# Second attention of a graph block: the source score as a 129th column of the Wh product

## The chip, the cores and the metric

The kernel runs on one core of a Trainium2 chip. The metric is the device time of one execution in microseconds (us); lower is better. TensorE (PE) multiplies matrices into PSUM, an accumulator memory of 8 banks; VectorE (DVE), ScalarE (ACT) and GpSimd (POOL) work element by element; SyncE (SP) issues DMAs. The engines run side by side and wait for each other by semaphores. Each engine takes its own instructions in order.

## The reference

The input is x (128 graphs, 128 nodes, 128 features) with an adjacency matrix for each graph. Four layers follow one another, each added onto x: an attention with a bilinear score, a linear layer, a second attention, and a mixture of experts. Only the second attention is touched:

```python
Wh = einsum('bnf,fo->bno', h, W)                 # h = layernorm(x)
src = Wh @ a[:F_out, 0]
dst = Wh @ a[F_out:, 0]
e = leaky_relu(src[:, :, None] + dst[:, None, :], negative_slope=0.2)
scores = where(adj > 0, e, -9e15)
attention = softmax(scores, axis=2)
h_prime = einsum('bij,bjo->bio', attention, Wh)
return relu(h_prime)
```

The score of row i and column j is src of i plus dst of j: src is one number a row, dst one number a column.

## The kernel before, in words

x stays in SBUF for the whole run. The 128 graphs are worked through in 32 groups of four; a graph fills 128 partitions and 128 columns, a group 512 columns. The stages are separate blocks; `make_weights` prepares the weights, `layer1` is the second attention.

In `layer1` each engine runs through numbered frames (`step(f)`), and a stage with lag n handles group "frame minus n"; `f.live(n)` says that there is such a group. The order inside a frame is written out by hand and is each engine's queue order. A group g goes through it like this:

- VectorE computes mean and variance of each row (`statistics`, L272) and the reciprocal root in 14 small steps (`Rstd.step`, L125 to L142), for two groups at once; the steps are laid between other work by `chain(...)`. The same steps carry the statistics of x after the layer, for the experts.
- GpSimd makes z, the normalised x (L291). TensorE transposes it (L284), ScalarE copies it to zT (L856).
- TensorE forms the scores in PSUM (bank S, two of them): L815 multiplies zT by dst_w, a weight whose 128 columns are all the same, which puts dst of the column into each row; four matmuls at L818 add src of the row by multiplying zT of a graph with src_w, again with 128 equal columns. L824 forms Wh with four matmuls into one bank, and ScalarE copies it to `xv` (L887).
- VectorE adds the mask (0 or a large number; the signs are turned, so that a minimum takes the place of a maximum) and takes the row minimum in one instruction per graph (L932, result t_s and nmin), then forms nmax (L938) and l_s (L940), the leaky relu of 512 columns.
- ScalarE takes the exponential (L299, result p_s), TensorE transposes it (L284), ScalarE copies it to pT (L873), TensorE multiplies with Wh (L833, bank O, two of them), ScalarE applies relu and the row scale (L865, h_s), VectorE adds it to x (L948).
- TensorE also sums the normalised rows of x after the layer for the experts' router (L842, one column a graph, bank MEAN).

ScalarE's frame has the order: zT copy, h_s of lag 4, pT of lag 3, exponential of lag 2, Wh copy of lag 1. TensorE's: transposes of z and of p_s (lag 3), scores and Wh (lag 1), product O (lag 3), sums (lag 8). An f32 matmul of this kernel shows as two passes, so that four matmuls show as eight instructions.

Of the kernel before, what the change touches and what calls it, by code (L numbers as in the profile page):

```python
# [23 lines left out]
GRP = 4  # L24
# [127 lines left out]
def make_weights(nc, m, a):  # L152

    with ExitStack() as ctx:  # L154
# [70 lines left out]
        @block.vector  # L225
        def _(v):
            chain = m.small
            n = [0]

            def mark(i):  # L230
                n[0] += 1
                i.then_inc(chain, 1)

            def settle():

                v.wait_ge(chain, n[0])

            v.wait_ge(s_in, N_IN)
            mark(v.memset(zero, 0.0))
            settle()  # L240
            for to, j, scale in ((a1b, 0, 1.0 / D), (a2b, 1, 1.0 / D), (asb, 2, -1.0), (adb, 3, -1.0)):
                mark(v.tensor_scalar(to, zero, vecs[:, j:j + 1], scale, ALU.add, ALU.mult))
            mark(v.tensor_scalar(m.bias_less[:, :], bias_row, 1.0, None, ALU.subtract))
            mark(v.memset(m.xv[:, :, :, 2 * D:], 1.0))
            mark(v.memset(m.ones[:, :], 1.0))
            v.wait_ge(s_pe, 1)
            mark(v.tensor_copy(wcT, bank(0, D)))
            mark(v.tensor_copy(a12T, bank(1, D)))
            mark(v.tensor_copy(wfT, bank(2, D)))
            mark(v.tensor_copy(wc1T, bank(3, D)))  # L250
            settle()
            v.sem_inc(s_dve, 1)
            mark(v.tensor_copy(m.w12[:, :], bk[:, 4, 0:2 * D]))
            mark(v.tensor_copy(m.wc[:, :], bank(5, D)))
            mark(v.tensor_scalar(m.wr[:, :], bank(6, EXPERTS), 1.0 / P, None, ALU.mult))
            v.wait_ge(s_pe, 2)
            mark(v.tensor_tensor(b_s, bank(0, D), a2b, ALU.add))
            settle()
            v.sem_inc(s_dve, 1)
            mark(v.tensor_copy(m.wf[:, :], bank(1, D)))  # L260
            mark(v.tensor_copy(m.src_w[:, :], bank(2, D)))
            mark(v.tensor_copy(m.dst_w[:, :], bank(3, D)))
            v.wait_ge(s_pe, 3)

            mark(v.tensor_scalar(m.m_w[:, :], bank(4, D), -1.0, None, ALU.mult))
            settle()
# [470 lines left out]
def layer1(nc, m):  # L737


    with ExitStack() as ctx:  # L740
# [13 lines left out]
        pt_done, pT_copied = sem("pt_done"), sem("pT_copied")  # L754
        o_done, rden_done, h_done = sem("o_done"), sem("rden_done"), sem("h_done")
        x_done, mean_done = sem("x_done"), sem("mean_done")
        mean_copied = sem("mean_copied")
        both = m.both
        rstd = Rstd(nc, both, rstd_done)
        bk = m.banks  # L760
        T_B, PT_B, WH_B, S_B, MEAN_B, O_B = 0, 1, 2, 3, 5, 6
        block = ctx.enter_context(nc.Block())

        @block.sync
# [31 lines left out]
        def _(pe):  # L796
            def step(f):
# [12 lines left out]
                if f.live(1):  # L810
                    s, q = f.group(1), f.slot(1, 2)
                    pe.wait_ge(zT_copied, s + 1)
                    if f.past(1, 2):
                        pe.wait_ge(s_read, GRP * (s - 1))
                    pe.matmul(bk[:, S_B + q, :], m.dst_w[:, :], m.zT[:, q, :], start=True, stop=False)  # L815
                    for j in range(GRP):
                        c = slice(j * D, (j + 1) * D)
                        i = pe.matmul(bk[:, S_B + q, c], m.zT[:, q, c], m.src_w[:, :], start=False, stop=j == GRP - 1)  # L818
                    i.then_inc(s_done, 1)
                    if f.past(1, 1):  # L820
                        pe.wait_ge(wh_copied, s)
                    for j in range(GRP):
                        c = slice(j * D, (j + 1) * D)
                        i = pe.matmul(bk[:, WH_B, c], m.zT[:, q, c], m.wc[:, :], start=True, stop=True)  # L824
                    i.then_inc(wh_done, 1)
                if f.live(3):
                    s, q, k = f.group(3), f.slot(3, 2), f.slot(3, 4)
                    pe.wait_ge(pT_copied, s + 1)
                    if f.past(3, 2):
                        pe.wait_ge(h_done, s - 1)  # L830
                    for j in range(GRP):
                        c = slice(j * D, (j + 1) * D)
                        i = pe.matmul(bk[:, O_B + q, c], m.pT[:, q, c], m.xv[:, k, j, D:2 * D],  # L833
                                      start=True, stop=True)
                    i.then_inc(o_done, 1)
                if f.live(8):
                    s, k = f.group(8), f.slot(8, 4)
                    pe.wait_ge(x_copied[k], 16 * (f.it - 1))
                    p = f.pair(8 + f.k % 2)
                    pe.wait_ge(rstd_done, (p + BEHIND + 1) * Rstd.STEPS)  # L840
                    for j in range(GRP):
                        i = pe.matmul(bk[:, MEAN_B, bass.ds(s * GRP + j, 1)], m.x_copy[:, k, j * D:(j + 1) * D],  # L842
                                      before_and_after(both.rstd, p, 1, GRP * (f.k % 2) + j, 1), start=True, stop=True)
                    i.then_inc(mean_done, 1)

# [3 lines left out]
        def _(act):  # L849
            def step(f):  # L850
# [6 lines left out]
                if f.live(4):  # L857
                    s, q = f.group(4), f.slot(4, 2)
                    act.wait_ge(o_done, s + 1)
                    act.wait_ge(rden_done, s + 1)  # L860
                    if f.past(4, 2):
                        act.wait_ge(x_done, s - 1)
                    for j in range(GRP):
                        c = slice(j * D, (j + 1) * D)
                        i = act.activation(m.h_s[:, q, c], bk[:, O_B + q, c], ACT.Relu,  # L865
                                           scale=m.rden[:, q, j:j + 1])
                    i.then_inc(h_done, 1)
                if f.live(3):
# [13 lines left out]
                if f.live(1):  # L882
                    s, k = f.group(1), f.slot(1, 4)
                    act.wait_ge(wh_done, s + 1)
                    if f.past(1, 4):
                        act.wait_ge(o_done, s - 3)
                    act.copy(m.xv[:, k, :, D:2 * D], by_graph(bk[:, WH_B, :])).then_inc(wh_copied, 1)  # L887

            run_frames(act, step, 4, 4)

# [1 line left out]
        def _(v):  # L892
            def step(f):
# [29 lines left out]
                if f.live(5):  # L923
# [6 lines left out]
                    for j in range(GRP):  # L930
# [2 lines left out]
                                               ALU.add, ALU.min, m.nmin[:, q, j:j + 1]).then_inc(s_read, 1)  # L933
                        chain(first + 1 + j)
                    v.wait_ge(s_read, GRP * (s + 1))
                    if f.past(5, 2):
                        v.wait_ge(p_ready, s - 1)
                    v.scalar_tensor_tensor(m.nmax[:, q, :], m.nmin[:, q, :], SLOPE, m.nmin[:, q, :], ALU.mult, ALU.min)\  # L938
# [19 lines left out]

            run_frames(v, step, 2 * BEHIND + 1, 4)
            v.wait_ge(mean_done, NG)  # L960
            v.tensor_copy(m.node_sums[:, :], bk[:, MEAN_B, 0:GRAPHS]).then_inc(mean_copied, 1)
            v.wait_ge(mean_copied, 1)


# [392 lines left out]
def kernel_program(nc, a, out):  # L1357
    with ExitStack() as ctx:
# [25 lines left out]
        m.ones = sb("ones", [P, D])  # L1384
        m.one_row = sb("one_row", [1, 2 * D])
        m.m_w = sb("m_w", [P, D])
        m.wf, m.wc = sb("wf", [P, D]), sb("wc", [P, D])
        m.src_w, m.dst_w = sb("src_w", [P, D]), sb("dst_w", [P, D])
        m.gamma, m.beta = sb("gamma", [P, D]), sb("beta", [P, D])
        m.w12 = sb("w12", [P, 2 * D])  # L1390
        m.wr = sb("wr", [P, EXPERTS])
# [78 lines left out]
```

## Time and profile before

| | us |
|---|---|
| median of 3 runs | 766.84 |
| lowest, highest | 762.3, 767.92 |
| the profiled execution | 765.15 |
| its span, first to last instruction | 762.9 |
| TensorE busy (matmul) | 674.0 |
| VectorE busy | 643.3 |
| ScalarE busy | 477.8 |
| GpSimd busy | 350.7 |

Busy times are averages over all stages. The second attention's loop lies between about 285 and 468 us of the span, so the views below are cut to it. The ends of matmuls are modelled, so a row of busy TensorE can hold waits; the distance between the starts of equal instructions in two groups is the safer measure of its pace.

### The profile page before, as it was taken

To read this page: it belongs to the slowest core of one execution; us is meant where nothing else is said; L and a number is where in the kernel's file an instruction comes from. 1 tells how busy PE (TensorE), PEld (TensorE's weight loads), DVE (VectorE), ACT (ScalarE), POOL (GpSimd) and SP (SyncE) were. 2 spreads that over 40 slices of the span, in tenths; PEclk is the share of its full clock that TensorE was granted. 3 is DMA by queue.
4 is the path that set the end of the run, shared out by engine and by line. 5 is a ranking of instruction groups with operands and counts; after the bars stand their busy time and mean duration, and the time that the engine had idled before them with its cause. 6 is when DMAs were issued, how large, how long until landed. Compare 5 with 4: busy or idle time off the path is not lost. (4 is left out here: it accounts for less than half of the span.)

```text
span 762.9 us, 20208 instructions
## 1 busy us (share of the span) xinstructions
PE 674.0 (88%) x5049; PEld 616.4 (81%) x5050; DVE 643.3 (84%) x2571; ACT 477.8 (63%) x1191; POOL 350.7 (46%) x548
## 2 busy tenths in 40 slices
PE   4799999999939878999999995799999999999990
PEld 3588878788739877889899885699999988898990
DVE  2889999999969979988888775366998988888997
ACT  0278878888868754977778780235656545555553
POOL 0356665666346435443434301235465644555542
PEclk9899999999988998999999995699999999999996
DMA  6664334221200001221212210233445444333523
GB/s 200 187 196 130 104 107 133 67 71 43 70 1 1 0 0 50 71 84 64 82 62 82 89 56 28 73 112 100 137 125 143 141 122 119 110 123 110 147 88 97
DMA packets 90920, 71.02 MB, mean 93 GB/s; under 512 B 6508, under 2 KB 82038, under 8 KB 90742
## 3 DMA queue, kind: packets, MB, share of 16 engines
q1 hardware_dynamic: 89844, 70.22, 29.5%
q10 hardware_dynamic: 1026, 0.27, 0.2%
q8 instruction: 15, 0.25, 0.1%
q14 instruction: 35, 0.29, 0.1%
HBM read 28.98 MB, written 8.45 MB: 49 GB/s over the span
## 5 line engine op out<-in xcount | busy, mean ns | idle before, releaser
L291 POOL TENSOR_SCALAR sb_z<-sb_X,sb_rstd_both,sb_shift_both 128x128 f32<-128x128 f32 x256 | 124.2, 500 | 126.7 <-PE banks L284 47.8
L1192 PE MATMUL banks<-sb_zT,sb_MASK 128*128 128x128 f32 x1024 | 138.0, 278 | 9.9 <-DVE sb_MASK L1284 9.8
L1266 ACT ACTIVATE sb_uT<-banks 128x512 f32<-128x512 f32 x128 | 76.5, 597 | 100.7 <-PE banks L1192 100.4
L1205 PE MATMUL banks<-sb_w2x,sb_uT 128*128 x1024 | 136.5, 276 | 0.7 <-DVE sb_MASK L1319 0.2
L1192 PEld LDWEIGHTS banks<-sb_zT,sb_MASK 128*128 128x128 f32 x1024 | 126.1, 194 | 12.2 <-issue 10.7
L1205 PEld LDWEIGHTS banks<-sb_w2x,sb_uT 128*128 128x128 f32 x1024 | 124.7, 192 | 2.4 <-issue 1.8
L1167 POOL TENSOR_TENSOR sb_xv<-sb_z,sb_e_s 128x512 f32<-128x512 f32 x32 | 41.1, 1283 | 133.0 <-issue 105.3
L299 ACT ACTIVATE sb_p_s<-sb_l_s,sb_nmax 128x128 f32<-128x128 f32 x256 | 91.5, 409 | 6.3 <-DVE sb_l_s L556 3.9
L291 POOL TENSOR_SCALAR sb_z<-sb_X,sb_rstd,sb_shift 128x128 f32<-128x128 f32 x128 | 73.8, 590 | 34.6 <-DVE sb_shift L142 31.3
L408 POOL TENSOR_TENSOR sb_X<-sb_X,sb_e_s 128x512 f32<-128x512 f32 x32 | 43.5, 1358 | 73.5 <-ACT sb_e_s L507 73.5
L284 PE MATMUL banks<-sb_consts,sb_z 128*128 128x128 f32 x384 | 60.7, 282 | 9.3 <-POOL sb_z L291 7.3
L436 PEld LDWEIGHTS banks<-sb_w,sb_zT 128*128 128x128 f32 x256 | 49.3, 192 | 21.0 <-issue 15.6
L1328 DVE SCALAR_TENSOR_TENSOR sb_t_s<-banks,sb_weight,sb_xv 128x128 f32<-128x128 f32 x128 | 44.0, 343 | 25.9 <-PE banks L1205 25.1
L1246 ACT ACTIVATE sb_xv<-sb_MASK,sb_shift,sb_rstd 128x128 f32<-128x128 f32 x128 | 57.9, 484 | 12.6 <-DVE sb_shift L142 12.5
L1284 DVE COPY sb_MASK<-sb_w1x 128x256 f32 x132 | 51.4, 452 | 15.0 <-issue 9.9
L436 PE MATMUL banks<-sb_w,sb_zT 128*128 128x256 f32 x256 | 61.2, 382 | 0.0
L284 PEld LDWEIGHTS banks<-sb_consts,sb_z 128*128 128x128 f32 x384 | 47.0, 149 | 10.9 <-issue 5.5
L316 DVE BATCH_NORM_STATS2 sb_all_stats<-sb_X 128x6 f32<-128x256 f32 (+1 forms) x128 | 51.2, 418 | 1.2 <-PEq L154 0.6
L932 DVE CUSTOM_DVE_ANT_0 sb_t_s<-banks,sb_mask 128x128 f32<-128x128 f32 x128 | 36.3, 284 | 17.0 <-PE banks L818 14.8
L454 PE MATMUL banks<-sb_xv,sb_pT 128*128 128x129 f32 x256 | 35.9, 283 | 14.2 <-DVE sb_h_s L587 13.7
L1173 POOL TENSOR_TENSOR sb_x_copy<-sb_X,sb_shift_beta 128x512 f32<-128x512 f32 x32 | 42.1, 1317 | 12.3 <-DVE sb_adj_in L1348 12.3
L818 PEld LDWEIGHTS banks<-sb_src_w,sb_zT 128*128 128x128 f32 x256 | 34.5, 196 | 15.9 <-issue 15.9
(194 smaller groups left out, 1572.7 us busy)
## 6 DMA issues: line engine op xcount, KB each, us to landing
sb_MASK<-sb_w1x SPq DMA_DIRECT2D x124, 128.0 KB, 2.0
sb_X<-in_x SPq DMA_DIRECT2D x32, 256.0 KB, 3.1
sb_adj_in<-in_adj SPq DMA_DIRECT2D x32, 256.0 KB, 3.3
sb_x_copy<-sb_X SPq DMA_DIRECT2D x32, 256.0 KB, 2.3
sb_e_s<-d_b SPq DMA_DIRECT2D x32, 256.0 KB, 3.5
out_x<-sb_adj_in SPq DMA_DIRECT2D x32, 256.0 KB, 2.3
sb_MASK<-sb_mask SPq DMA_DIRECT2D x32, 128.0 KB, 2.9
sb_mask<-sb_MASK SPq DMA_DIRECT2D x32, 128.0 KB, 2.0
```

What stands on the lines that cost most here:

```text
L284: i = pe.transpose(to[:, j * D:(j + 1) * D], of[:, j * D:(j + 1) * D], ident)
L291: i = pool.tensor_scalar(z[:, j * D:(j + 1) * D], m.X[:, bass.ds(s * W + j * D, D)], rstd[:, j:j + 1], shift[:, j:j + 1], ALU.mult, ALU.add)
L299: i = act.activation(m.p_s[:, q, j * D:(j + 1) * D], m.l_s[:, q, j * D:(j + 1) * D], ACT.Exp, bias=m.nmax[:, q, j:j + 1], scale=-1.0, accu ...
L316: v.bn_stats(m.all_stats[:, bass.ds(s * GRP + j, 2), :].rearrange("p a b -> p (a b)"), m.X[:, bass.ds(s * W + j * D, 2 * D)].rearrange("p ...
L408: pool.tensor_tensor(grp(m.X, s), grp(m.X, s), m.e_s[:, q, :], ALU.add).then_inc(ex_done, 1)
L436: i = pe.matmul(bk[:, XV_B + j // 2, (j % 2) * 2 * D:(j % 2 + 1) * 2 * D], m.zT[:, q, j * D:(j + 1) * D], m.w12[:, :], start=True, stop=True)
L1192: i = pe.matmul(bk[:, H_B + j % 2, n * P:(n + 1) * P], m.w1_top[:, q, TOPK * j + n // CH, (n % CH) * P:(n % CH + 1) * P], m.zT[:, q, j * D ...
L1205: i = pe.matmul(bk[:, Y_B + j, n * D:(n + 1) * D], m.g_s[:, j % 2, (n * CH + c) * P:(n * CH + c + 1) * P], w2[:, bass.ds(e[n] + c * D, D)] ...
L1246: act.activation(m.f_s[:, k, c], m.o_s[:, k, c], ACT.Identity, bias=m.shift[:, r, GRP * odd + j:GRP * odd + j + 1], scale=m.rstd[:, r, GRP ...
L1266: act.activation(m.g_s[:, j % 2, :], bk[:, H_B + j % 2, :], ACT.Gelu).then_inc(g_ready, 1)
L1284: i = v.tensor_copy(m.w1_top[:, q, n, :], w1[:, bass.ds(e[n], FF)])
L1328: v.scalar_tensor_tensor(m.y_s[:, j, :], bk[:, Y_B + j, 0:D], m.weight[:, bass.ds(s * (GRP * TOPK) + TOPK * j, 1)], m.r_s[:, k, c], ALU.mu ...
```

## The change

The source score is no longer put into the scores by TensorE. The weight `src_w` is dropped, and its first column becomes column 128 of `wc`, the weight of Wh (128x129 now). The four matmuls at L824 thus give Wh and, in a 129th column, src of each row. They write into two banks instead of one, two graphs each. ScalarE's copy carries 4x129 columns into `xv`, whose last column was there already. The four matmuls of L818 are gone, 128 in all, 256 with their two passes.

VectorE, behind its four row minima, waits for ScalarE's copy of the same group, adds src as a per-row scalar to each graph's 128 columns of t_s (four tensor_scalar), adds the four src columns to nmin, waits for these five, and goes on to nmax and l_s.

The banks: S moves from 3, 4 to 4, 5; Wh takes 2, 3; MEAN moves from 5 to 6; O has bank 7 alone instead of 6, 7, and the product O of a group waits for the relu of the group before it, not of the one before that.

```diff
-            mark(v.tensor_copy(m.src_w[:, :], bank(2, D)))
+            mark(v.tensor_copy(m.wc[:, D:D + 1], bank(2, D)[:, 0:1]))
...
-        T_B, PT_B, WH_B, S_B, MEAN_B, O_B = 0, 1, 2, 3, 5, 6
+        T_B, PT_B, WH_B, S_B, MEAN_B, O_B = 0, 1, 2, 4, 6, 7
+        MEAN, O = bk[:, MEAN_B, 0:GRAPHS], bk[:, O_B, :]
+        wh_src = bk[:, WH_B:WH_B + 2, 0:2 * (D + 1)].rearrange("p b (j n) -> p b j n", j=2)
...
-                    pe.matmul(bk[:, S_B + q, :], m.dst_w[:, :], m.zT[:, q, :], start=True, stop=False)
-                    for j in range(GRP):
-                        c = slice(j * D, (j + 1) * D)
-                        i = pe.matmul(bk[:, S_B + q, c], m.zT[:, q, c], m.src_w[:, :], start=False, stop=j == GRP - 1)
-                    i.then_inc(s_done, 1)
+                    pe.matmul(bk[:, S_B + q, :], m.dst_w[:, :], m.zT[:, q, :], start=True, stop=True).then_inc(s_done, 1)
                     if f.past(1, 1):
                         pe.wait_ge(wh_copied, s)
                     for j in range(GRP):
-                        c = slice(j * D, (j + 1) * D)
-                        i = pe.matmul(bk[:, WH_B, c], m.zT[:, q, c], m.wc[:, :], start=True, stop=True)
+                        i = pe.matmul(wh_src[:, j // 2, j % 2, :], m.zT[:, q, j * D:(j + 1) * D], m.wc[:, :],
+                                      start=True, stop=True)
                     i.then_inc(wh_done, 1)
...
-                    if f.past(3, 2):
-                        pe.wait_ge(h_done, s - 1)
+                    if f.past(3, 1):
+                        pe.wait_ge(h_done, s)
...
-                    act.copy(m.xv[:, k, :, D:2 * D], by_graph(bk[:, WH_B, :])).then_inc(wh_copied, 1)
+                    act.copy(m.xv[:, k, :, D:].rearrange("p (b j) n -> p b j n", b=2), wh_src).then_inc(wh_copied, 1)
...
                     v.wait_ge(s_read, GRP * (s + 1))
+                    v.wait_ge(wh_copied, s + 1)
+                    for j in range(GRP):
+                        c = slice(j * D, (j + 1) * D)
+                        v.tensor_scalar(m.t_s[:, q, c], m.t_s[:, q, c], m.xv[:, k, j, 2 * D:], None, ALU.add)\
+                         .then_inc(src_added, 1)
+                    v.tensor_tensor(m.nmin[:, q, :], m.nmin[:, q, :], m.xv[:, k, :, 2 * D:].rearrange("p j a -> p (j a)"),
+                                    ALU.add).then_inc(src_added, 1)
+                    v.wait_ge(src_added, (GRP + 1) * (s + 1))
```

On VectorE, one group inside the loop of the second attention before, from its last row minimum to the first row minimum of the next group (the line numbers are those of the kernel before):

```order
L932 ISA sb_t_s,sb_nmin<-banks,sb_mask 128x128
L932 ISA sb_nmin 128x1
L136 TENSOR_TENSOR sb_rt_both<-sb_rt_both,sb_nhv_both 128x16
L938 SCALAR_TENSOR_TENSOR sb_nmax<-sb_nmin 128x4
L940 SCALAR_TENSOR_TENSOR sb_l_s<-sb_t_s 128x512
L138 SCALAR_TENSOR_TENSOR sb_ra_both<-sb_rt_both,sb_seed_both 128x16
L948 TENSOR_TENSOR sb_X<-sb_X,sb_h_s 128x512
```

The same place now (line numbers of the changed kernel, in which L932, L938, L940 and L948 have become L931, L945, L947 and L955):

```order
L931 ISA sb_t_s,sb_nmin<-banks,sb_mask 128x128
L931 ISA sb_nmin 128x1
L136 TENSOR_TENSOR sb_rt_both<-sb_rt_both,sb_nhv_both 128x16
L938 TENSOR_SCALAR sb_t_s<-sb_t_s,sb_xv 128x128 x4
L940 TENSOR_TENSOR sb_nmin<-sb_nmin,sb_xv 128x4
L945 SCALAR_TENSOR_TENSOR sb_nmax<-sb_nmin 128x4
L947 SCALAR_TENSOR_TENSOR sb_l_s<-sb_t_s 128x512
L138 SCALAR_TENSOR_TENSOR sb_ra_both<-sb_rt_both,sb_seed_both 128x16
L955 TENSOR_TENSOR sb_X<-sb_X,sb_h_s 128x512
```

Five instructions stand between the row minima and nmax that were not there; nothing else on VectorE's queue has moved.

## Rows read from the trace of the kernel before

**Rows 1.** Table by stretches: busy us (instructions) of each engine, granted clock, DMA.
```profile
core 0: us, PE busy (x) PEld busy (x) DVE busy (x) ACT busy (x) POOL busy (x), PEclk, DMA share, GB/s
...
340.00:430.00 90.00, 90.00 (x722) 81.87 (x721) 76.31 (x397) 70.52 (x258) 35.14 (x68) 1.00 0.21 75
...
450.00:468.00 18.00, 14.67 (x94) 14.00 (x93) 12.62 (x61) 6.36 (x23) 0.00 (x0) 0.72 0.15 58
490.00:740.00 250.00, 241.18 (x2118) 237.59 (x2116) 214.07 (x681) 135.29 (x265) 130.86 (x179) 1.00 0.39 120
```

**Rows 2.** Timeline, PE, one group: start us, duration us, engine, line, operation.
```profile
384.29 1.02 PE L815 MATMUL banks<-sb_zT,sb_dst_w 128*128 128x512 f32 x2
...
385.15 1.05 PE L818 MATMUL banks<-sb_src_w,sb_zT 128*128 128x128 f32 x8
...
386.04 1.06 PE L824 MATMUL banks<-sb_wc,sb_zT 128*128 128x128 f32 x8
...
389.54 1.02 PE L815 MATMUL banks<-sb_zT,sb_dst_w 128*128 128x512 f32 x2
```

**Rows 3.** List of waits, 285 to 470 us: waited us in total, times, longest.
```profile
DVE sb_t_s L932 <- PE banks L818: 14.8, 14, 2.3
```

**Rows 4.** Timeline, VectorE: first row minima of groups, statistics; idle time before in brackets.
```profile
319.44 0.29 DVE L932 CUSTOM_DVE_ANT_0 sb_t_s<-banks,sb_mask 128x128 f32<-128x128 f32 x1
...
322.33 2.75 DVE L272 BATCH_NORM_STATS2 sb_stats_both<-sb_X 128x6 f32<-128x256 f32 x8
...
325.65 0.29 DVE L932 CUSTOM_DVE_ANT_0 sb_t_s<-banks,sb_mask 128x128 f32<-128x128 f32 x1
...
328.80 0.29 DVE L932 CUSTOM_DVE_ANT_0 sb_t_s<-banks,sb_mask 128x128 f32<-128x128 f32 x1
...
381.17 0.29 DVE L932 CUSTOM_DVE_ANT_0 sb_t_s<-banks,sb_mask 128x128 f32<-128x128 f32 x1 [0.89 <-PE banks L818]
...
391.75 0.29 DVE L932 CUSTOM_DVE_ANT_0 sb_t_s<-banks,sb_mask 128x128 f32<-128x128 f32 x1 [0.86 <-PE banks L818]
```

**Rows 5.** Timeline, VectorE: from the last row minimum of a group to l_s.
```profile
388.91 0.08 DVE L932 DVE_READ_ACCUMULATOR2_ANT sb_nmin<- 128x1 f32 x1
...
389.02 0.16 DVE L938 SCALAR_TENSOR_TENSOR sb_nmax<-sb_nmin 128x4 f32<-128x4 f32 x1
389.11 0.68 DVE L940 SCALAR_TENSOR_TENSOR sb_l_s<-sb_t_s 128x512 f32<-128x512 f32 x1
```

**Rows 6.** Timeline, VectorE, setup: four additions of a per-row scalar, and the next.
```profile
9.34 0.87 DVE L242 TENSOR_SCALAR sb_h_s<-sb_e_s 128x128 f32<-128x128 f32 x4
10.13 0.21 DVE L243 TENSOR_SCALAR sb_bias_less<-sb_e_s 1x128 f32<-1x128 f32 x1
```

**Rows 7.** Timeline, VectorE, behind the loop: small steps that depend on each other.
```profile
461.49 0.17 DVE L127 TENSOR_SCALAR sb_nhv_both<-sb_stats_both 128x8 f32<-128x8 f32 x1
461.70 0.17 DVE L129 TENSOR_SCALAR sb_seed_both<-sb_var_both 128x8 int32<-128x8 int32 x1
```

**Rows 8.** Timeline, a filling frame: l_s, exponential, Wh copy.
```profile
296.09 0.68 DVE L940 SCALAR_TENSOR_TENSOR sb_l_s<-sb_t_s 128x512 f32<-128x512 f32 x1
...
296.81 0.40 ACT L299 ACTIVATE sb_p_s<-sb_l_s,sb_nmax 128x128 f32<-128x128 f32 x1 [1.00 <-DVE sb_l_s L940]
...
298.36 0.56 ACT L887 COPY sb_xv<-banks 128x512 f32<-128x512 f32 x1
```

**Rows 9.** Timeline, start of the loop: GpSimd's z and VectorE's small steps.
```profile
285.30 3.48 POOL L291 TENSOR_SCALAR sb_z<-sb_X,sb_rstd_both,sb_shift_both 128x128 f32<-128x128 f32 x8 [7.81 <-POOLq L606]
...
287.11 0.40 DVE L127 TENSOR_SCALAR sb_nhv_both<-sb_stats_both 128x8 f32<-128x8 f32 x1
...
287.54 0.40 DVE L129 TENSOR_SCALAR sb_seed_both<-sb_var_both 128x8 int32<-128x8 int32 x1
...
289.02 0.17 DVE L134 TENSOR_TENSOR sb_rt_both<-sb_ra_both 128x8 f32<-128x8 f32 x1
```

**Rows 10.** Timeline, expert stage: VectorE's copies and GpSimd's additions.
```profile
605.55 3.06 DVE L1284 COPY sb_MASK<-sb_w1x 128x256 f32 x4 [0.72 <-issue]
605.84 1.33 POOL L1167 TENSOR_TENSOR sb_xv<-sb_z,sb_e_s 128x512 f32<-128x512 f32 x1 [3.05 <-issue]
```

More of the change, by code:

```diff
@@ L253, in _ @@
             mark(v.tensor_copy(m.w12[:, :], bk[:, 4, 0:2 * D]))
-            mark(v.tensor_copy(m.wc[:, :], bank(5, D)))
+            mark(v.tensor_copy(m.wc[:, 0:D], bank(5, D)))
             mark(v.tensor_scalar(m.wr[:, :], bank(6, EXPERTS), 1.0 / P, None, ALU.mult))
@@ L756, in layer1 @@
         x_done, mean_done = sem("x_done"), sem("mean_done")
+        src_added = sem("src_added")
         mean_copied = sem("mean_copied")
@@ L828, in step @@
                     pe.wait_ge(pT_copied, s + 1)
-                    if f.past(3, 2):
-                        pe.wait_ge(h_done, s - 1)
+                    if f.past(3, 1):
+                        pe.wait_ge(h_done, s)
                     for j in range(GRP):
                         c = slice(j * D, (j + 1) * D)
-                        i = pe.matmul(bk[:, O_B + q, c], m.pT[:, q, c], m.xv[:, k, j, D:2 * D],
+                        i = pe.matmul(O[:, c], m.pT[:, q, c], m.xv[:, k, j, D:2 * D],
                                       start=True, stop=True)
@@ L841, in step @@
                     for j in range(GRP):
-                        i = pe.matmul(bk[:, MEAN_B, bass.ds(s * GRP + j, 1)], m.x_copy[:, k, j * D:(j + 1) * D],
+                        i = pe.matmul(MEAN[:, bass.ds(s * GRP + j, 1)], m.x_copy[:, k, j * D:(j + 1) * D],
                                       before_and_after(both.rstd, p, 1, GRP * (f.k % 2) + j, 1), start=True, stop=True)
@@ L864, in step @@
                         c = slice(j * D, (j + 1) * D)
-                        i = act.activation(m.h_s[:, q, c], bk[:, O_B + q, c], ACT.Relu,
+                        i = act.activation(m.h_s[:, q, c], O[:, c], ACT.Relu,
                                            scale=m.rden[:, q, j:j + 1])
@@ L960, in _ @@
             v.wait_ge(mean_done, NG)
-            v.tensor_copy(m.node_sums[:, :], bk[:, MEAN_B, 0:GRAPHS]).then_inc(mean_copied, 1)
+            v.tensor_copy(m.node_sums[:, :], MEAN).then_inc(mean_copied, 1)
             v.wait_ge(mean_copied, 1)
@@ L1386, in kernel_program @@
         m.m_w = sb("m_w", [P, D])
-        m.wf, m.wc = sb("wf", [P, D]), sb("wc", [P, D])
-        m.src_w, m.dst_w = sb("src_w", [P, D]), sb("dst_w", [P, D])
+        m.wf, m.wc = sb("wf", [P, D]), sb("wc", [P, D + 1])
+        m.dst_w = sb("dst_w", [P, D])
         m.gamma, m.beta = sb("gamma", [P, D]), sb("beta", [P, D])
```

## The prediction

> **What bounds the kernel now.** I read the table by stretches first, to find the second attention's loop (285 to 468 us) and see who is full in it; then the timeline of one group of four graphs; then the list of waits; last the timeline of VectorE (DVE). The profiled execution took 765.15 us (span 762.9), 1.7 below the median of the runs shown, 766.84. The sum is made against 765.15.
>
> TensorE (PE) shows as busy all of the time from 340 to 430 us, at a granted clock of 1.00 [rows 1]. A full PE row can hide a wait, so I took its pace from the timeline. One group goes from the S product at 384.29 to the next at 389.54: 5.25 us. In it the source-score matmuls start at 385.15 and Wh's at 386.04, so the source part holds PE for 0.89 us [rows 2].
>
> VectorE is hardly less full. Its busy time there is 76.31 of 90 us, 4.46 us a group [rows 1], but its small gaps count too. Its row-minimum instructions start at 319.44 and 328.80 with no wait on PE between them: two groups in 9.36 us, 4.68 a group [rows 4]. Later the same two groups take 10.58 us (381.17 to 391.75), and 0.86 us of it is a wait for PE [rows 4]. Without that they would take 9.72, 4.86 a group. So the engines stand at 5.25 (PE) against 4.7 to 4.9 (VectorE). The list of waits gives what VectorE loses to PE in the whole loop: 14.8 us in 14 waits [rows 3]. **That is all that a faster PE can give back as long as VectorE works as before**, though 32 x 0.89 = 28.5 us of matmuls go. ScalarE (ACT) needs 70.52 x 5.25 / 90 = 4.1 us a group [rows 1] and is third.
>
> **The change, part by part.** *Removed from PE:* four matmuls a group (each runs as two passes, hence 256), 0.89 us [rows 2]; PE then needs 5.25 - 0.89 = 4.36 us a group. *Wh with 129 columns:* by the same rows 8 passes of 128 columns take 0.89 us, so 8 more columns add under 0.01 us a group. ScalarE's copy of 516 for 512 elements is as little. The setup's copy of one column instead of 128 saves at most 0.2 us once. These go at nothing.
>
> *Added to VectorE, behind the fourth row minimum and before the product that yields nmax:* four tensor_scalar on 128x128, one 128x4 addition, one wait for all five. Today nmax starts 0.11 us behind the last accumulator read, and l_s 0.09 behind nmax [rows 5], so there is no gap into which the new work could slip; all of it delays l_s and everything behind it on the queue. Prices: the same operation with a pointer scalar stands in the setup, four from 9.34 with the next instruction at 10.13, so 0.20 us each [rows 6], 0.79 for four. The small addition must be complete before nmax may start; such a dependent step costs 0.20 us [rows 7]. Two more waits in the instruction stream: I take 0.05 each, an estimate from the 0.11 us that one wait takes today in [rows 5]. Sum **1.1 us a group**. Ends: 0.9 where the waits cost nothing and the addition hides in part; 2.0 where each of the four waits for GpSimd (POOL), below. I take 1.1 because [rows 6] is the same form on the same engine.
>
> *The new wait on ScalarE's copy of Wh:* VectorE now needs that copy, which stands behind the softmax of the group before. In a filling frame, l_s starts at 296.09 (0.68 long), the first exponential at 296.81, the copy at 298.36 with 0.56 us [rows 8]. So the copy is done 298.92 - 296.77 = 2.15 us behind the end of l_s. In the shorter kind of frame the row minima start 3.15 us apart (325.65, 328.80) [rows 4], so from the start of one l_s to the next place of nmax, now of the additions, are 3.15 - 0.09 = 3.06 us, and less the 0.68 of l_s 2.4. VectorE arrives just later than the copy; every second frame has 2.75 us of statistics more [rows 4]. I cost this wait at nothing; if the copy came 0.5 us late in the short frames, it would cost 16 x 0.3 or so, 5 us.
>
> *PSUM:* S keeps two banks, Wh gets two, O falls from two to one. The product O of group s now waits for the relu of s - 1. It already waits for the pT copy of s, which stands behind that relu on ScalarE's queue, so the new wait ends earlier than the old one, in the tail too. Nothing.
>
> *The sum.* VectorE's group becomes 4.7 to 4.9 + 1.1 = 5.8 to 6.0 us, above PE's 4.36 and ScalarE's 4.1. VectorE becomes the bound; PE's saving turns into waits of PE. Work added: 32 x 1.1 = 35.2. Waits recovered: 14.8 [rows 3]. Net **+20.4 us**: 765.15 + 20.4 = 785.6. The same additions break even at 14.8 / 32 = 0.46 us a group.
>
> **The rivals.**
>
> *A, GpSimd holds up the additions.* Beside GpSimd's z (285.30, 3.48 us long) VectorE's small operations take 0.40 us and start 0.43 apart, against 0.17 when z is over [rows 9]; in the expert stage four copies take 3.06 us beside GpSimd's two-input operations [rows 10]. The Trainium skill, "GPSIMD Engine Reference", Specifications, says that GpSimd's SBUF interfaces are shared with VectorE, with contention for VectorE instructions in a two-port mode or with two SBUF inputs; the trace agrees. If the four additions met z in each group, they would cost 4 x 0.43 = 1.72, the group's addition 2.0 us, and the sum 32 x 2.0 - 14.8 = +49: 814 us. Against it: z runs right behind the shift of each pair, when VectorE is in 2.75 us of statistics and then row minima; two groups of z are 3.5 us [rows 9], so they end ahead of the additions. A third of the groups meeting z would give 32 x 1.4 - 14.8 = +30, 795. Chance of a sum near or above 793: 0.12.
>
> *B, the additions are nearly free, and the kernel gets faster.* This is the other side: VectorE's pace would stay at 4.7 to 4.9 and the 14.8 us come back whole, 765.15 - 14.8 = 750 us. It decides itself at 0.46 us a group, and gives over 1% (below 759.2) only under (14.8 - 6) / 32 = 0.28 us. [rows 6] speaks against it: four instructions alone are 0.79 us, and [rows 5] leaves no hole for them. Chance 0.03.
>
> *C, within 1%.* The additions would have to cost 0.28 to (14.8 + 9.3) / 32 = 0.75 us, or VectorE's present groups hold waits that no row names and that the longer group takes in (the late pairs' 9.72 against 9.36 is 0.36 of that kind, 0.18 x 27 = 5 us). About 770. Chance 0.07.
>
> *D, the clock.* A PE that idles a quarter of each group may be given 1.2 GHz. The granted clock was 0.72 over the tail of this loop, where PE still showed 14.67 of 18 us busy, but 1.00 over the 250 us of the expert stage [rows 1]. At the lower level a group would need 2 x 4.36 = 8.7 us, above VectorE's 5.9: held through the loop, 27 x 2.8 = 76 us more, 860. The Trainium skill, "TensorE: Matmul & The Clock Gate", "What's actually happening", says the clock follows how busy the engine has been. Here its work per group stays 83% of what it is. Chance 0.03.
>
> **How the numbers follow.** Forecast (VectorE is the bound, additions 0.9 to 1.4 us): 0.75, from 32 x 0.9 - 14.8 = +14 (779) to 32 x 1.4 - 14.8 = +30 (795). Predicted: 786. The range must hold 8 in 10: 776 to 795 takes in the forecast and the nearer parts of A and C. A measurement of this kernel can tell about 1% (7.7 us) from no change. Faster by over 1%: B, 0.03. Within 1% (up to 774.5): C, 0.07. Slower: the rest, 0.90.
>
> **What would show it.** Right: no matmul of source scores; PE's rows with idle time or long "busy" matmuls that wait, S products some 5.9 us apart between 340 and 450 where they are 5.25; VectorE's row minima never waiting for PE after the first group; tensor_scalar on t_s 0.20 us apart; nmax some 1.2 us behind the last accumulator read. Both loops otherwise alike, with the stages before 285 us and behind the loop unchanged but for some 2 us of where the clock's steps fall. A would show additions of 0.4 us apart with z beside them; the Wh wait would show as idle time of VectorE before the first addition, released by ScalarE's copy; D as a granted clock under 1.00 between 300 and 450. The prediction is wrong if VectorE's two groups take under 11 us.

## The result, and the profile after

The changed kernel takes **787.45 us** (median of 4 runs, 785.63 to 791.19) against 767.38 for the kernel before on the same chip (4 runs, 762.3 to 770.56): a ratio of 1.027, 95% interval 1.021 to 1.034. Its profiled execution took 786.72 us, with a span of 784.4, which is 21.5 more than the 762.9 of before. Here and below a median is over all executions of a kernel, while a ratio leaves out those over 1.5% above the fastest of the same kernel, so that the two need not match to the last tenth of a per cent.

The list of waits of the changed kernel, 285 to 490 us (waited us in total, times, longest), first:

```profile
ACT sb_p_s L299 <- DVE sb_l_s L947: 26.7, 21, 2.9
...
PE banks L284 <- ACT sb_p_s L299: 16.6, 15, 3.0
...
PE banks L832 <- ACT sb_pT L872: 16.1, 13, 2.1
...
DVE sb_t_s L931 <- issue: 2.4, 12, 0.2
...
DVE sb_t_s L938 <- ACT sb_xv L886: 1.2, 2, 0.8
```

The row of [rows 3], VectorE's row minima waiting for PE's scores, has no successor: the 14.8 us are no longer listed as a wait. ScalarE now waits for VectorE's l_s, and PE for ScalarE. The engine that the others wait for, and that hardly waits for any in the loop, is the bound: VectorE, with 1.2 us in two waits for the copy of Wh.

The table by stretches (busy us of each engine, granted clock, DMA), beside [rows 1]:

```profile
340.00:430.00 90.00, 73.69 (x520) 60.75 (x519) 82.83 (x437) 64.08 (x228) 26.55 (x61) 1.00 0.18 66
430.00:450.00 20.00, 18.14 (x111) 14.94 (x109) 18.51 (x95) 13.99 (x51) 7.14 (x15) 0.83 0.22 79
...
450.00:468.00 18.00, 16.01 (x119) 13.73 (x118) 16.07 (x93) 15.47 (x59) 0.81 (x2) 1.00 0.16 59
490.00:740.00 250.00, 230.90 (x1973) 224.88 (x1974) 202.43 (x656) 126.93 (x248) 122.00 (x168) 0.96 0.37 116
```

PE's busy time between 340 and 430 fell from 90.00 to 73.69 us, VectorE's rose from 76.31 to 82.83, and ScalarE's fell from 70.52 to 64.08, though it works no less on each group: it gets through fewer groups in 90 us.

VectorE's timeline (start us, duration, engine, line, operation, idle time before) from a group's first row minimum to the next group's, beside [rows 5]:

```profile
389.00 0.29 DVE L931 CUSTOM_DVE_ANT_0 sb_t_s<-banks,sb_mask 128x128 f32<-128x128 f32 x1 [0.16 <-issue]
...
390.10 0.08 DVE L931 DVE_READ_ACCUMULATOR2_ANT sb_nmin<- 128x1 f32 x1
...
390.21 0.87 DVE L938 TENSOR_SCALAR sb_t_s<-sb_t_s,sb_xv 128x128 f32<-128x128 f32 x4
391.00 0.15 DVE L940 TENSOR_TENSOR sb_nmin<-sb_nmin,sb_xv 128x4 f32<-128x4 f32 x1
391.19 0.16 DVE L945 SCALAR_TENSOR_TENSOR sb_nmax<-sb_nmin 128x4 f32<-128x4 f32 x1
391.27 0.68 DVE L947 SCALAR_TENSOR_TENSOR sb_l_s<-sb_t_s 128x512 f32<-128x512 f32 x1
...
393.12 0.29 DVE L931 CUSTOM_DVE_ANT_0 sb_t_s<-banks,sb_mask 128x128 f32<-128x128 f32 x1 [0.18 <-issue]
```

Four additions take 0.79 us, the small one 0.19 until nmax may start, and nmax stands 1.09 us behind the last accumulator read (390.10 to 391.19) where it stood 0.11 behind [rows 5]: 0.98 us more.

PE's timeline, S products of this group and of the one two later:

```profile
387.45 1.02 PE L818 MATMUL banks<-sb_zT,sb_dst_w 128*128 128x512 f32 x2
388.31 1.05 PE L822 MATMUL banks<-sb_wc,sb_zT 128*128 128x129 f32 x8
390.53 1.16 PE L832 MATMUL banks<-sb_xv,sb_pT 128*128 128x128 f32 x8 [1.17 <-ACT sb_pT L872]
...
399.05 1.02 PE L818 MATMUL banks<-sb_zT,sb_dst_w 128*128 128x512 f32 x2
```

From 387.45 to 399.05 is 11.60 us for two groups (5.80 each, 5.25 before [rows 2]), and PE's gap now shows openly: 1.17 us of waiting for pT. VectorE's row minima over the groups 17 to 20 give 11.70 us for two groups, 5.85 each.

**Where the 21.5 us lie.** I measured four stretches in both traces:

| stretch, us | before | changed | difference |
|---|---|---|---|
| start to the loop's first row minimum | 294.81 | 293.32 | -1.5 |
| loop: first row minimum of group 0 to that of group 31 | 154.56 | 173.33 | +18.8 |
| behind it, to the copy of the node sums | 18.43 | 19.41 | +1.0 |
| expert stage: first to last of its 32 output additions | 215.75 | 219.21 | +3.4 |

The rest (between the last two rows, and the end) makes -0.2. The loop and its tail carry +19.8; the +1.0 of the tail is the additions of the last group. The other two rows are in code that the change touches in one small copy alone. Over the 13 traces of this document the first row runs from 290.66 to 295.00 us and the last from 203.86 to 222.45, so neither difference can be laid to the change. Nor can it be ruled out for the last: the kernel before had 215.75 and 218.49 there in two traces, the changed one 219.21 and 222.37.

### The profile page after: what moved, and what is told of

It reads as the page before. It is cut to its first block and busy times, and to the rows that moved or that the text cites. A ratio compares the mean times of both kernels' runs of the same rounds, so it can differ in the third digit from the quotient of the medians.

```text
span 784.4 us, 19905 instructions
## 1 busy us (share of the span) xinstructions
PE 660.6 (84%) x4793; PEld 592.6 (76%) x4794; DVE 674.3 (86%) x2731; ACT 479.8 (61%) x1191; POOL 342.6 (44%) x548
## 5 line engine op out<-in xcount | busy, mean ns | idle before, releaser
L291 POOL TENSOR_SCALAR sb_z<-sb_X,sb_rstd_both,sb_shift_both 128x128 f32<-128x128 f32 x256 | 116.1, 470 | 152.8 <-DVE sb_shift_both L142 106.1
L1199 PE MATMUL banks<-sb_zT,sb_MASK 128*128 128x128 f32 x1024 | 138.3, 279 | 11.9 <-DVE sb_MASK L1291 11.7
L1291 DVE COPY sb_MASK<-sb_w1x 128x256 f32 x132 | 59.4, 512 | 15.7 <-issue 9.7
L284 PE MATMUL banks<-sb_consts,sb_z 128*128 128x128 f32 x384 | 61.3, 284 | 10.5 <-POOL sb_z L291 8.5
L284 PE MATMUL banks<-sb_consts,sb_p_s 128*128 128x128 f32 x256 | 40.8, 283 | 16.7 <-ACT sb_p_s L299 16.6
L832 PE MATMUL banks<-sb_xv,sb_pT 128*128 128x128 f32 x256 | 38.3, 295 | 16.7 <-ACT sb_pT L872 16.1
L832 PEld LDWEIGHTS banks<-sb_xv,sb_pT 128*128 128x128 f32 x256 | 32.6, 199 | 22.5 <-ACT sb_pT L872 22.5
L454 PE MATMUL banks<-sb_xv,sb_pT 128*128 128x129 f32 x256 | 37.8, 293 | 13.7 <-DVE sb_h_s L587 12.6
```

The lines of the kernel that those rows point to most:

```text
L284: i = pe.transpose(to[:, j * D:(j + 1) * D], of[:, j * D:(j + 1) * D], ident)
L291: i = pool.tensor_scalar(z[:, j * D:(j + 1) * D], m.X[:, bass.ds(s * W + j * D, D)], rstd[:, j:j + 1], shift[:, j:j + 1], ALU.mult, ALU.add)
L832: i = pe.matmul(O[:, c], m.pT[:, q, c], m.xv[:, k, j, D:2 * D], start=True, stop=True)
L1199: i = pe.matmul(bk[:, H_B + j % 2, n * P:(n + 1) * P], m.w1_top[:, q, TOPK * j + n // CH, (n % CH) * P:(n % CH + 1) * P], m.zT[:, q, j * D ...
L1291: i = v.tensor_copy(m.w1_top[:, q, n, :], w1[:, bass.ds(e[n], FF)])
```

## Experiments

In what follows, "the loop" is the second row of this table and "the tail" the third. The loop is the sharpest measure at hand: for the kernel before it was 154.56 us in one trace and 154.57 in another, while the whole execution varies by 1%. For the changed kernel two traces gave 173.33 and 175.20, so near that kernel a difference under 2 us says little by itself. The kernel before, run beside the experiments, had medians of 762.2 to 763.6 us.

### The additions away

Theory: the additions alone make VectorE the bound. This kernel is the changed one without them, so that src is left out of the result.

```diff
-                    v.wait_ge(wh_copied, s + 1)
-                    for j in range(GRP):
...
-                        v.tensor_scalar(m.t_s[:, q, c], m.t_s[:, q, c], m.xv[:, k, j, 2 * D:], None, ALU.add)\
...
-                    v.tensor_tensor(m.nmin[:, q, :], m.nmin[:, q, :], m.xv[:, k, :, 2 * D:].rearrange("p j a -> p (j a)"),
...
-                    v.wait_ge(src_added, (GRP + 1) * (s + 1))
```

> The changed kernel without VectorE's five additions and their two waits (so the row's own score is left out of the result); PE's part and the banks as changed. My theory: PE's saving is worth only what VectorE lost to PE before, 14.8 us, so 767.4 - 14.8 = about 752 us, VectorE at 4.7 to 4.9 us a group. Rival 1, the banks, the single O bank or ScalarE's copy of 129 columns carry part of the slowdown: then clearly above 755. Rival 2, PE's 0.89 us a group comes back whole once the additions are gone: 767.4 - 28.5 = 739.

Measured: 754.62 us, ratio 0.981 (0.970 to 0.992); loop 143.2, tail 18.43 as before (one trace). So a PE with less to do gives the loop 154.6 - 143.2 = 11.4 us, not the 14.8 of [rows 3], and the additions cost it 173.3 - 143.2 = 30.1 us in 31 groups, 0.97 each. Both halves of the sum are there, each measured alone. The whole run gains less than the loop, 8.7 us against the 763.29 of the kernel before beside it; its expert stage took 220.89 us in the trace.

### The additions alone

The kernel before, with its source-score matmuls in place, and the same block of five additions on VectorE (they add 1.0, a constant, so the result is not the reference's).

```diff
+                    v.wait_ge(wh_copied, s + 1)
+                    for j in range(GRP):
...
+                        v.tensor_scalar(m.t_s[:, q, c], m.t_s[:, q, c], m.xv[:, k, j, 2 * D:], None, ALU.add)\
...
+                    v.tensor_tensor(m.nmin[:, q, :], m.nmin[:, q, :], m.xv[:, k, :, 2 * D:].rearrange("p j a -> p (j a)"),
...
+                    v.wait_ge(src_added, (GRP + 1) * (s + 1))
```

> The kernel before with VectorE's five additions and waits alone; the source matmuls stay on PE and the additions add the constant 1.0 that stands in the last column of xv (so each row's scores are raised by 1). My theory: with VectorE as the bound, PE's saving is worth nothing, and this takes what the changed kernel takes, 787 us +- 3; VectorE's two groups take 11.6 to 11.8 us, and PE (5.25 a group) hides beneath it. Rival, the saving still pays part of the bill in the changed kernel: then this is slower than it by 5 us or more, 792 or above.

Measured: 790.53 us, ratio 1.035 (1.028 to 1.042); loop 173.18 against 173.33 of the changed kernel. In its table by stretches:

```profile
340.00:430.00 90.00, 83.43 (x648) 73.68 (x646) 82.73 (x430) 63.56 (x227) 27.68 (x64) 1.00 0.18 66
```

PE does 83.43 us of work instead of 73.69 and VectorE 82.73 instead of 82.83; the loop does not notice. Once VectorE is the bound, 256 matmuls more or fewer are worth less than the 1.9 us by which two traces of the changed kernel differ. The whole run is 3.1 us above the changed one, half a us beyond the expected 787 +- 3 and short of the rival's 792. The kernel before beside them had 763.29 and 767.38, and the intervals of the ratios overlap (1.028 to 1.042, 1.021 to 1.034), so the totals decide nothing; the expert stage was 3.2 us longer in the trace (222.45 against 219.21).

### One bank for the product O

The kernel before with only the bank change that the new layout needs: O in one bank, its product waiting for the relu of the group before.

```diff
-                    if f.past(3, 2):
-                        pe.wait_ge(h_done, s - 1)
+                    if f.past(3, 1):
+                        pe.wait_ge(h_done, s)
```

> The kernel before with one bank for the product O and the stricter wait on the relu of the group before. My theory: that wait always ends before the pT copy that the product waits for anyway, so nothing: 767 +- 3. Rival: the lost second bank costs PE a few tenths of a us a group while PE is the bound, 32 x 0.2 = 6 us or more, 773.

Measured: 765.42 us, ratio 1.005 (1.001 to 1.009); loop 154.59, tail 18.43, both as before to a few hundredths. The 0.5% is in neither, and no trace shows where it lies. So one bank for O costs the loop nothing while PE is the bound; in the changed kernel it was not tried alone.

### The small addition first

The dependent step should cost less if other work lies between the small addition and nmax. It moves ahead of the four tensor_scalar, nmax waits for it alone, and l_s for all five.

```diff
+                    v.tensor_tensor(m.nmin[:, q, :], m.nmin[:, q, :], m.xv[:, k, :, 2 * D:].rearrange("p j a -> p (j a)"),
...
                     for j in range(GRP):
...
-                    v.tensor_tensor(m.nmin[:, q, :], m.nmin[:, q, :], m.xv[:, k, :, 2 * D:].rearrange("p j a -> p (j a)"),
...
-                    v.wait_ge(src_added, (GRP + 1) * (s + 1))
+                    v.wait_ge(src_added, (GRP + 1) * s + 1)
...
+                    v.wait_ge(src_added, (GRP + 1) * (s + 1))
```

> The changed kernel with the 128x4 addition to nmin ahead of the four additions to t_s, nmax waiting for it alone and l_s for all five. Theory: the dependent step of 0.2 us behind the four additions disappears from the chain, so 0.1 to 0.2 us a group less, 3 to 6 us: 782 to 784. Rival, VectorE's pace is set by the number of instructions and not by the dependence: 787, no change.

Measured: 780.54 us, ratio 1.025 (1.017 to 1.032); loop 171.26, 2.1 less than the changed one, under what was expected. By itself that is little more than two traces of the changed kernel differ by, but each group shows it: from the last row minimum to l_s it takes 1.31 us instead of 1.39. The wait left nmax and came back ahead of l_s. The dependency was worth 0.08 us a group, not 0.1 to 0.2. (The total is lower by more, since its expert stage took 212.61.)

### One wide addition

Part of the cost may go with the number of instructions rather than of elements. t_s gets 129 columns a graph, the last being the row minimum, so that one addition of 516 columns takes the place of five, and one leaky relu serves both t_s and the minimum.

```diff
-                    for j in range(GRP):
...
-                    v.tensor_tensor(m.nmin[:, q, :], m.nmin[:, q, :], m.xv[:, k, :, 2 * D:].rearrange("p j a -> p (j a)"),
+                    v.tensor_tensor(tw[:, q, :, :], tw[:, q, :, :], m.xv[:, k, :, 2 * D:].to_broadcast([P, GRP, D + 1]),
...
-                    v.scalar_tensor_tensor(m.nmax[:, q, :], m.nmin[:, q, :], SLOPE, m.nmin[:, q, :], ALU.mult, ALU.min)\
-                    v.scalar_tensor_tensor(m.l_s[:, q, :], m.t_s[:, q, :], SLOPE, m.t_s[:, q, :], ALU.mult, ALU.min)\
+                    v.scalar_tensor_tensor(lw[:, q, :, :], tw[:, q, :, :], SLOPE, tw[:, q, :, :], ALU.mult, ALU.min)\
```

> The changed kernel with nmin kept as a 129th column of t_s, so that one 516-column tensor_tensor replaces the five additions and one 516-column leaky relu replaces the products that give nmax and l_s. Theory: one pass of 0.60 to 0.7 us between starts for four of 0.20 and a dependent one of 0.20, and nmax's 0.09 gone; 0.3 us a group less than the changed kernel, 32 x 0.3 = 10 us, about 777; loop about 163. Rival, VectorE's pace is set by what it waits for and not by its own instructions: no change from 787.

Measured: 774.96 us, ratio 1.018 (1.011 to 1.025); loop 162.85, 10.5 less. VectorE's timeline:

```profile
341.62 0.08 DVE L935 DVE_READ_ACCUMULATOR2_ANT sb_t_s<- 128x1 f32 x1
...
341.74 0.70 DVE L940 TENSOR_TENSOR sb_t_s<-sb_t_s,sb_xv 128x516 f32<-128x516 f32 x1
342.47 0.70 DVE L945 SCALAR_TENSOR_TENSOR sb_l_s<-sb_t_s 128x516 f32<-128x516 f32 x1
```

One addition and the step behind it take 0.73 us where five took 0.98, and nmax's own 0.08 is gone as well: 0.33 a group. Little of that comes from having four times the columns in an instruction (0.73 against 0.79); most from the two small steps that went. The Trainium skill, "VectorE: DVE Perf Modes", "The TRN2 errata", gives (N+151)/0.96 ns for an f32 addition of two tensors; for 516 columns that would be an estimate of 695 ns, and the trace's 0.70 us agrees.

### Back to PE: the mask as a matmul

If VectorE is the bound and PE has room, work should move the other way. The mask enters PSUM by one bf16 matmul with an identity, and src rides as the per-row scalar of the row-minimum pass. No additional pass over t_s is left. That needs Wh's copy before the row minima, so ScalarE's copy is moved ahead of its exponentials.

```diff
-                    pe.matmul(bk[:, S_B + q, :], m.dst_w[:, :], m.zT[:, q, :], start=True, stop=True).then_inc(s_done, 1)
+                    pe.matmul(bk[:, S_B + q, :], m.dst_w[:, :], m.zT[:, q, :], start=True, stop=False)
+                    pe.matmul(bk[:, S_B + q, :], m.ident16[:, :], m.mask[:, (f.k - 1) % 4, :], start=False, stop=True)\
...
-                        v.tensor_tensor_reduce(m.t_s[:, q, c], bk[:, S_B + q, c], m.mask[:, k, c], 1.0, 3.0e38,
+                        v.tensor_scalar(m.t_s[:, q, c], bk[:, S_B + q, c], m.xv[:, k, j, 2 * D:], 3.0e38,
+                                        ALU.add, ALU.min, accum_out=m.nmin[:, q, j:j + 1]).then_inc(s_read, 1)
```

> The changed kernel with its five additions folded into the row-minimum pass: TensorE adds the mask into S by one more matmul (identity and mask in bf16, 512 columns), VectorE's four passes add the source score as a per-row scalar and take the minimum, and ScalarE's copy of Wh stands ahead of the softmax of the group before. Theory: VectorE is back at its work without the additions (the loop took 143.2 us in the run without them) plus at most 0.06 us a pass for the pointer scalar, 0.24 a group, 8 us; PE stays under it at 4.4 plus at most 0.43. Loop about 151 us against 154.6 before and 173.3 changed, total 3 us below the kernel before (ratio 0.99 to 1.0). Rival, the mask's matmul or the earlier wait on ScalarE's copy becomes the bound: loop over 160.

Measured: 762.67 us, ratio 1.002 (0.996 to 1.009); loop 151.69, as expected, while the 3 us expected of the whole run do not show. PE's timeline of one group, then VectorE's:

```profile
385.93 1.02 PE L820 MATMUL banks<-sb_zT,sb_dst_w 128*128 128x512 f32 x2
386.79 0.38 PE L821 MATMUL banks<-sb_mask,sb_ident 128*128 128x512 bf16 x1
387.00 1.05 PE L826 MATMUL banks<-sb_wc,sb_zT 128*128 128x129 f32 x8
```

```profile
387.60 0.34 DVE L935 TENSOR_SCALAR_CACHE_REDUCE sb_t_s<-banks,sb_xv 128x128 f32<-128x128 f32 x1
...
387.96 0.34 DVE L935 TENSOR_SCALAR_CACHE_REDUCE sb_t_s<-banks,sb_xv 128x128 f32<-128x128 f32 x1
...
388.34 0.16 DVE L941 SCALAR_TENSOR_TENSOR sb_nmax<-sb_nmin 128x4 f32<-128x4 f32 x1
```

The mask costs PE 0.21 us (386.79 to 387.00). The row minima are 0.36 apart (387.60 to 387.96) instead of 0.29, some 0.27 us a group. nmax again follows the last row minimum directly.

This loop is 8.5 us longer than the one without additions, 0.27 us a group on average, but that agreement is chance. From group 5 to group 27 it takes 109.05 us against 106.42, only 0.12 a group. The other 5.9 us lie in the five groups before and the four behind, where the row minima now wait for ScalarE's copy of Wh, as its list of waits says:

```profile
DVE sb_t_s L935 <- ACT sb_xv L882: 4.3, 5, 1.5
```

So 0.98 us of additions became 0.12 in the middle of the loop, and a wait for Wh at both of its ends.

The same kernel with ScalarE's copy left behind the exponentials:

> As mask_on_pe, but ScalarE's copy of Wh stays behind the softmax. Theory: in every second (short) frame VectorE wants the copy 1.2 us behind the end of l_s, and it comes 2.15 us behind it, so up to 0.95 us of waiting in 16 groups, 15 us: loop about 165. Rival: ScalarE runs ahead enough and the order does not matter, the same loop as mask_on_pe.

Measured: 776.83 us, ratio 1.021 (1.014 to 1.028); loop 167.82, against 165 expected. Its list of waits names the cause:

```profile
DVE sb_t_s L935 <- ACT sb_xv L890: 22.6, 17, 1.9
```

These 17 waits, through most of the loop in every second group, make the loop 16.1 us longer than mask_on_pe's. The prediction had feared such a wait for the changed kernel and judged that its place behind four row minima was just late enough; here, with the place 1.2 us earlier, it opens.

Last, the mask on PE together with the 129-column rows of the wide addition:

> mask_on_pe with nmin as a 129th column of t_s, so that one 516-column leaky relu gives l_s and nmax. Theory: nmax's 0.08 us a group goes from VectorE, 32 x 0.08 = 2.6 us: loop about 149 (151.7 in mask_on_pe, 154.6 before), total some 5.5 us below the kernel before, ratio 0.99 to 0.995, at the edge of what the runs can tell. Rival: ScalarE, whose order was changed, or PE sets the pace by now, and the loop stays at 151 to 152.

Measured: **751.64 us, ratio 0.988 (0.983 to 0.993)**, the only version with src in its result that beats the kernel before, by 1.2%. Its loop took 151.59 us against 149 expected, and 151.14 in a second trace (below), so the rival's 151 to 152 is what came. From group 5 to group 27 it takes 107.88 us against mask_on_pe's 109.05: 0.05 a group instead of 0.08. At the start that is lost again: the first five groups take 25.07 us instead of 23.81 (24.69 in the second trace), as the row minima wait longer for Wh's copy. The profiled execution took 763.53 us, far above the median.

### Three repeats

The kernel before, the last kernel and the changed kernel, each once more, to see how much two traces of one program differ.

> The kernel before, once more, for its trace alone: how far the expert stage (first to last of the 32 output additions, 215.75 us before, 219.2 in the changed kernel) differs between two executions of one kernel. If by 3 us or more, the changed kernel's 3.4 us there are not the change's doing; if by under 1 us, they are.

> mask_on_pe_wide once more, for its trace: its profiled execution took 763.5 us where the median of its runs is 751.6. If my account of the loop holds, the loop is 149 to 152 us again and what differs lies in the expert stage (214.5 us there, first to last output addition) or in the stretch between. If the loop is at 145 or less, the trace seen was not typical of the loop either.

> The changed kernel once more, for its trace: loop 173.3 us as in its first trace (to 1 us), expert stage anywhere from 212 to 223 us.

Measured: 768.98, 748.66 and 789.86 us. Loops: 154.57 (before: 154.56), 151.14 (151.59) and 175.20 (173.33). Expert stages: 218.49 (215.75), 203.86 (214.47) and 222.37 (219.21). The kernel before differs by 2.7 us between its two traces, under the 3 that would have cleared the change of the 3.4 and over the 1 that would have blamed it, so that stays open. The changed kernel's loop missed its expectation by 0.9 us; its granted clock is taken up further down.

Of the 10.6 us that the last kernel gains in the medians (762.24 to 751.64), the traced loops account for 3.0 to 3.4 (154.56 to 151.59 and 151.14). Its second trace also has 11.9 us less in the expert stage than the first of the kernel before, its first trace 1.3 less, though the code there is the same in all these kernels. What goes with that stage's length shows in one group of the page, VectorE's 132 copies of the experts' weights (busy us, mean ns | idle before). The last kernel's second trace:

```profile
L1289 DVE COPY sb_MASK<-sb_w1x 128x256 f32 x132 | 33.0, 314 | 14.2 <-issue 9.4 <-PE banks L1197 4.7
```

The changed kernel:

```profile
L1291 DVE COPY sb_MASK<-sb_w1x 128x256 f32 x132 | 59.4, 512 | 15.7 <-issue 9.7
```

The mean was 452 and 490 ns in the two traces of the kernel before. The copies are stretched when they meet GpSimd's two-input operations, as in [rows 10]. In every one of the 13 traces the copies beside which GpSimd does nothing take 0.29 us on average. Those that overlap a two-input operation by over a tenth of their length are 39 of the 132 in the changed kernel, at a mean of 1.05 us, and 16 in the last kernel's second trace, at 0.49. That the Trainium skill, "GPSIMD Engine Reference", "Specifications", has VectorE and GpSimd share SBUF interfaces agrees with this. Over the traces the mean copy and the stage's length rise together (314 ns and 203.86 us, 414 and 212.61, 452 and 215.75, 490 and 218.49, 521 and 222.45), though not in strict proportion (no_adds: 520 ns and 220.89 us; wide_add: 443 and 216.64). What makes the two meet more often in one execution than in another, and whether the changes of the loop have a part in it, no run shows. So it stays open why the last kernel's runs gain more than its loop.

## Why the prediction came out as it did

- **VectorE becomes the bound: shown.** Its row minima wait for PE nowhere, PE's saving is worth nothing that can be told from the wander of 1.9 us (adds_only, 173.18 against 173.33), and S products are 5.80 us apart, row minima 5.85, in the 5.8 to 6.0 of the sum.
- **The additions, 1.1 us a group: the term was sized too high, 0.98.** The four at 0.20 are exact. The dependent small step, put at 0.20, was 0.19. What did not appear was 0.10 for two added waits in the instruction stream: the first addition starts 0.11 us behind the last accumulator read (390.10 to 390.21), as nmax did, and the second wait lies within the 0.19. Over 32 groups that is 3.8 us too much.
- **The recovered wait, 14.8 us: sized too high, 11.4 to 11.6.** The kernel without additions gives 11.4; the changed kernel itself 32 x 0.98 - 19.8 = 11.6. Its 1.2 us of waiting for Wh's copy is counted in that. Two things make the difference. First, the 0.86 us in [rows 4] were not all waiting for PE. Group 20, whose first row minimum carries that wait, still has 0.24 us ahead of it in no_adds:

```profile
386.77 0.29 DVE L931 CUSTOM_DVE_ANT_0 sb_t_s<-banks,sb_mask 128x128 f32<-128x128 f32 x1 [0.24 <-issue]
```

  A wait in the list holds everything from the last instruction to this one, so what lies beneath it only shows once it is gone. All idle time ahead of the loop's row minima falls by 13.4 us in no_adds, from 17.0 to 3.5. Second, VectorE's own work in the loop grew by 2.05 us, from 130.70 to 132.75 us busy. While PE was the bound, GpSimd's z ran beside VectorE's statistics:

```profile
373.67 1.75 POOL L291 TENSOR_SCALAR sb_z<-sb_X,sb_rstd_both,sb_shift_both 128x128 f32<-128x128 f32 x4 [2.77 <-DVE sb_shift_both L142]
373.73 2.75 DVE L272 BATCH_NORM_STATS2 sb_stats_both<-sb_X 128x6 f32 x8 [0.16 <-DVE sb_shift_both L142]
```

  In no_adds one of its halves meets the small steps behind them, which are stretched (here to 0.31 us; the seed step has a mean of 0.28 instead of 0.17 there, the variance step 0.24 instead of 0.14):

```profile
372.62 1.73 POOL L291 TENSOR_SCALAR sb_z<-sb_X,sb_rstd_both,sb_shift_both 128x128 f32<-128x128 f32 x4 [0.91 <-PE banks L284]
...
373.22 0.31 DVE L125 TENSOR_SCALAR sb_var_both<-sb_stats_both 128x16 f32<-128x16 f32 x1
...
374.07 0.31 DVE L129 TENSOR_SCALAR sb_seed_both<-sb_var_both 128x16 int32<-128x16 int32 x1
```

  13.4 - 2.05 is the 11.4 that the loop gained. The prediction took the row in the list as what PE could give back; it was an upper end.
- **The sum.** Loop and tail +19.8 against +20.4. The two errors of size, -3.8 and +3.2, nearly cancelled each other, by luck; the rest of the agreement, 784.4 against 762.9 + 20.4 = 783.3 us of span, is the start (-1.5) and the expert stage (+3.4), which the sum had at nothing. That part of the agreement is luck: the start differed by 2.3 us between the two traces of the changed kernel and the expert stage by 3.2.
- **The wait for Wh's copy, nothing or 5 us:** 1.2 us in two waits in the list, at groups 2 and 28; nothing in the middle of the loop. Mask_on_pe_copy_late shows how near it was.
- **The single O bank, nothing: shown for the kernel before** (one_o_bank, 154.59); no_adds, which has it too, leaves no room for a cost that shows. **Wh with 129 columns, nothing:** in both traces the eight passes show 1.05 or 1.06 us.
- **Rival A, GpSimd holds up the additions:** the four stand 0.20 apart in all 32 groups, not 0.4. It is out for the additions; in no_adds GpSimd's z lengthened VectorE's small steps by 2 us in all. **Rival B, additions nearly free:** out; with the additions away altogether the kernel takes 754.62. **Rival C, within 1%:** out for the changed kernel. Its second way, 5 us of unnamed waits taken in, would by the prediction's own sum have led to 780 and not to 770. Such idle time exists, 2.4 us of "issue" in twelve row minima of the changed kernel, but the kernel before has 1.6 us of it in eight, and the additions are not taken in by it.
- **Rival D, the clock: it came, in a small size.** The prediction gave 1.00 over the loop. Between 430 and 450 it is 0.83, and within that:

```profile
436.00:437.00 1.00, 0.18 (x2) 0.00 (x0) 1.00 (x12) 1.00 (x5) 0.00 (x0) 1.00 0.00 0
...
440.00:441.00 1.00, 0.42 (x2) 0.42 (x3) 1.00 (x10) 1.00 (x5) 0.00 (x0) 0.50 0.00 0
```

PE stood nearly idle around 436 us (busy 0.18 of 1 us) and waited again ahead of 440.58; from some point behind 439 to one behind 446 it was granted 0.50, the 1.2 GHz level. The S product took 1.91 us in it (441.49) instead of 1.02. PE and then ScalarE fall behind, and VectorE waits for Wh's copy:

```profile
452.18 0.48 DVE L938 TENSOR_SCALAR sb_t_s<-sb_t_s,sb_xv 128x128 f32<-128x128 f32 x2 [0.79 <-ACT sb_xv L886]
```

That is 0.79 us. In changed_again the granted clock was 0.84 over 340 to 450 us, with several such falls, and the loop 1.9 us longer; in adds_only, where PE has more to do, it stayed at 1.00 and the loop took 173.18. The prediction's price of 76 us was for a clock that stays down; a fall of a few us is mostly caught by the slack that PE has. The Trainium skill, "TensorE: Matmul & The Clock Gate", "What's actually happening", says that the clock goes by how busy the engine was. The trace agrees in that the fall came behind idle gaps of PE, but gaps of the same size left the clock at 1.00 for the 90 us before.

## What to carry to other kernels

Work that is taken from an engine is worth only the wait that the next engine has for it; work that is put on that next engine costs its whole length. So compare the two paces first: here 5.25 and 4.7 to 4.9 us a group left room for 11.4 / 31 = 0.37 us, and the change needed 0.98. A listed wait is the most that its removal can give, since some idle time may lie beneath it and the engines that move up may meet. If two engines stand that close, spend the freed engine's time on something the other one does now (the mask as a bf16 matmul, 0.21 us of PE for 0.7 of VectorE over the whole loop), and measure the stretch that was changed, since a stage behind it may wander by more than the gain.

## What was not expected of the hardware

- **VectorE takes longer for two groups in the hardware loop than in unrolled frames.** The first frames of this stage are unrolled, the later ones run in a hardware loop. In the kernel before two groups take 9.36 us in the unrolled frames; in the hardware loop, without the wait for PE, 9.72 [rows 4]. In the changed kernel it is 11.23 against 11.70, in no_adds 9.51 against 9.87. The idle time ahead of row minima shows as "issue", 0.16 to 0.25 us. Why is open; waits computed in registers are a guess that no run tested.
- **One stage, same code, 204 to 222 us.** The expert stage's length over 13 traces runs from 203.86 to 222.45 us, 18.6 us, nearly as much as the whole effect of the change. Two traces of one program differed by 2.7 us (before), 3.2 (changed) and 10.6 (mask_on_pe_wide).
- **The clock fell inside the loop for a few us at a time.** It was 1.00 from 340 to 430 us with PE's gaps of some 1.2 us in every other group, and 0.50 from 440 to 446 us behind one such gap. Why that gap and not the others is open.
- **A row minimum with a per-row scalar is slower than one with a mask tile.** 0.36 us apart (TENSOR_SCALAR_CACHE_REDUCE from PSUM, 128x128) against 0.29, though it reads one tensor instead of two.
